# Eight-core two-layer adjacency kernel: attention rows of batches 1 to 3 broadcast through a DRAM scratch instead of on TensorE, with a new order of work

**Trace summary.** One profiled execution on the slowest core, in us unless ns is written; L12 is line 12 of the kernel. 1 busy time (PEld: TensorE's weight loads), 2 busy tenths in 40 slices (PEclk: granted clock), 3 DMA queues, 4 the chain that ended last, 5 costly groups with the idle time before them and its releaser, 6 DMA issues.

```text
span 171.8 us, 2781 instructions; the slowest of 8 cores (169.8 to 171.8 us)
## 1 busy us (share of the span) xinstructions
PE 162.8 (95%) x891; PEld 139.0 (81%) x891; DVE 123.6 (72%) x360; ACT 80.7 (47%) x163; POOL 35.4 (21%) x46
## 2 busy tenths in 40 slices
PE   6996987899989999999999999999999999999992
PEld 6994856779878888887888889988888989987881
DVE  1969959999999974767963966906860096599862
ACT  2647771979686366182111795042621250336400
POOL 1353552099950200060000130300000011000000
PEclk9999999999999999999999999999999999999999
DMA  4999980000000000000000000000000000030054
GB/s 137 266 300 240 346 286 19 2 0 0 4 0 0 2 4 0 0 0 0 4 0 0 0 2 0 6 0 0 0 4 0 0 0 0 0 126 2 2 198 166
DMA packets 4045, 9.08 MB, mean 53 GB/s; under 512 B 832, under 2 KB 1344, under 8 KB 4032
## 3 DMA queue, kind: packets, MB, share of 16 engines
q1 hardware_dynamic: 4032, 8.92, 16.5%
HBM read 6.82 MB, written 2.10 MB: 52 GB/s over the span
## 4 chain that ended last, share of the span: by engine, by line
PE 76%; DVE 13%; DMA 5%; issue 3%; ACT 2%; POOL 0%; DVEq 0%; POOLq 0%; ACTq 0%; SPq 0%
PE bank L648 18%; PE bank L649 18%; PE bank L650 18%; DMA x_res<-x_dram 5%; PE bank L770 4%; PE bank L771 4%; PE bank L665 4%; PE bank L653 2%; DVE z_term L1085 2%; PE bank L735 2%; PE bank L783 2%; DVE k_pos L1057 2%; DVE p_lo L1074 2%; DVE bn L997 1%; DVE wov_lo L965 1%
## 5 line engine op out<-in xcount | busy, mean ns | idle before, releaser
L1113 DVE SCALAR_TENSOR_TENSOR z_lo<-z_hi,bank 128x512 fp32r<-128x512 f32 x16 | 10.4, 682 | 13.8 <-ACT z_hi L463 13.8
L770 PE MATMUL bank<-z_hi 128*128 128x256 f32 x64 | 15.7, 285 | 0.0
L771 PE MATMUL bank<-z_hi,z_lo 128*128 128x256 f32 x64 | 15.5, 282 | 0.0
L463 ACT ACTIVATE z_hi<-bank 128x512 fp32r<-128x512 f32 x16 | 9.0, 598 | 13.8 <-PE bank L650 10.6
L1085 DVE SCALAR_TENSOR_TENSOR z_term<-c_row,col_v,bank 128x512 f32<-128x512 f32 x16 | 11.4, 741 | 4.8 <-ACT bank L416 4.8
L997 DVE BATCH_NORM_STATS2 bn<-x_res 128x6 f32<-128x512 f32 x16 | 10.7, 684 | 5.6 <-DMA x_res<-x_dram 5.5
L283 POOL TENSOR_TENSOR rstd<-var,minus_half 128x2 f32<-128x2 f32 x7 | 5.6, 794 | 38.8 <-DVE var L1007 38.8
L648 PE MATMUL bank<-ht_hi,lang_hi 128*128 128x512 f32 x32 | 13.0, 406 | 0.0
L648 PE MATMUL bank<-p_hi,ha_hi 128*128 128x512 f32 x32 | 13.0, 405 | 0.0
L648 PE MATMUL bank<-wov_hi,ht_hi 128*128 128x512 f32 x32 | 12.9, 403 | 0.0
L648 PE MATMUL bank<-ht_hi,grav_hi 128*128 128x512 f32 x32 | 12.7, 396 | 0.0
(11 more groups left out here) (147 smaller groups left out, 442.3 us busy)
## 6 DMA issues: line engine op xcount, KB each, us to landing
out_dram<-x_res SPq DMA_DIRECT2D x7, 256.0 KB, 2.6
x_res<-x_dram SPq DMA_DIRECT2D x3, 512.0 KB, 8.4
k_both<-w_vo_dram SPq DMA_DIRECT2D x2, 512.0 KB, 5.9
x_res<-w_vo_dram SPq DMA_DIRECT2D x2, 512.0 KB, 9.4
h<-w_lang_t_dram SPq DMA_DIRECT2D x2, 512.0 KB, 13.7
k_both<-w_grav_t_dram SPq DMA_DIRECT2D x2, 512.0 KB, 9.5
x_res<-x_dram SPq DMA_DIRECT2D x2, 256.0 KB, 3.1
ae_f<-adj_ext_dram SPq DMA_DIRECT2D x2, 129.0 KB, 3.9
```

Source lines behind the costliest of these rows:

```text
L463: act.activation(z_hi[:, e], z_bank[kind, i, e][:], ACT.Copy, scale=0.5).then_inc(s_zhi[kind], 1)
L770: pe.matmul(o, z_hi[:, e, m], z_hi[:, e, own], start=e == 0, stop=False)
L771: mm = pe.matmul(o, z_lo[:, e, m], z_hi[:, e, own], start=False, stop=e == NB - 1)
L1113: dve.scalar_tensor_tensor(out=z_lo[:, e], in0=z_hi[:, e].bitcast(fp32), scalar=-2.0, in1=z_bank[kind, i, e][:], op0=ALU.mult, op1=ALU.add ...
```

**Old kernel.**

| what | value |
|---|---|
| time, median of 3 runs | 174.65 us |
| profiled execution: its own time / span of its slowest core | 173.99 us / 171.8 us |
| PE busy | 162.8 us (95%) |
| DVE busy | 123.6 us (72%) |
| ACT busy | 80.7 us (47%) |
| POOL busy | 35.4 us (21%) |
| chain that ended last | PE 76%, DVE 13%, DMA 5%, issue 3% |

**Computes.**

```python
h = relu(layernorm(x))                                    # x: (32, 256, 512)
q = einsum('c,bcn->bn', wq, h);  k = einsum('c,bcn->bn', wk, h)
scores = q[:, None, :] + k[:, :, None]
scores = where(scores > 0, scores, 0.01 * scores)
att = softmax(scores, axis=-1)
agg = einsum('bcn,bmn->bcm', h, att)
x = x + relu(einsum('oc,bcm->bom', adj, agg) + bm[None, :, None])
h = relu(layernorm(x))                                    # second layer
# z_l, z_g, v from h (512x512 weights), K from two gram matrices, masked by adj
x = x + (K @ (h @ W_V.T)) @ W_O.T
```

**Modification.** For batches 1 to 3 the columns v, c and b (12 columns in one tile) are transposed once on TensorE, copied out of PSUM, written to a DRAM scratch, and read back by three DMAs that broadcast them to all partitions. 1/Z goes the same way with four columns. Batch 0 keeps the broadcast transposes. `p_low` and `z_part` read rows in SBUF instead of PSUM; `k_pos` is made by ScalarE; the bias and the two scalars come with the load of the adjacency matrix; 30 warm-up transposes stand in place of 41; and the lists of all engines and the banks are ordered anew.

```diff
+            def send_rows(n):
+                sp.wait_ge(s_rowout, n)
+                sp.dma_start(rows_sent[n], row_out[:, n % 2]).then_inc(s_rowsent, 16)
+            def fetch_v(n):
+                sp.wait_ge(s_rowsent, 16 * n)
+                if n >= 2:
+                    sp.wait_ge(s_plo, NB * (n - 1))
+                sp.dma_start(v_row[:, n % 2], rows_sent[n:n + 1, 0:NB].rearrange("a k p -> a (k p)").to_broadcast([128, N])
+                             ).then_inc(s_vin[n], 16)
+            def fetch_cb(n):
+                sp.wait_ge(s_rowsent, 16 * n)
+                sp.wait_ge(s_zsum, NB * n)
+                # c_row and b_row likewise, one DMA each
+            def send_rz(n):
+                sp.wait_ge(s_rzout, n)
+                sp.dma_start(rz_sent[n], rz_out[:, n % 2]).then_inc(s_rzsent, 16)
+            def fetch_rz(n):
+                # rz_row likewise
...
-            load_bm()
-            load_scalars()
+            send_rows(1)
+            fetch_cb(1)
+            fetch_v(1)
+            send_rz(1)
+            fetch_rz(1)
+            send_rows(2)
+            fetch_v(2)
+            fetch_cb(2)
+            send_rows(3)
+            fetch_v(3)
+            fetch_cb(3)
+            send_rz(2)
+            fetch_rz(2)
+            send_rz(3)
+            fetch_rz(3)
...
+            def rows_take(n):
+                act.wait_ge(s_ct, n)
+                if n >= 3:
+                    act.wait_ge(s_rowsent, 16 * (n - 2))
+                copy(row_out[:, n % 2], ct_bank[n][0:3 * NB, 0:128]).then_inc(s_rowout, 1)
...
+            def cols_transpose(n, *free):
+                ready(*free)
+                pe.wait_ge(s_cols, n + 1)
+                pe.wait_ge(s_colv, n + 1)
+                pe.transpose(ct_bank[n][0:3 * NB, 0:128], cols[:, n], ident[:]).then_inc(s_ct, 1)
+            def z_transpose(n, *free):
+                ready(*free)
+                pe.wait_ge(s_zinv, n + 1)
+                pe.transpose(zt_bank[n][0:NB, 0:128], z_inv[:, n], ident[:]).then_inc(s_zt, 1)
...
-            warm(41, bank[0])
+            warm(30, bank[0])
...
-            rz_to_row(0)
-            q_row(1, s_ovlo, 3)
-            wov_part(3, 2)
-            wov_part(3, 3)
-            k_row(1, s_rz, 1)
-            attend(0, 0, s_qmax, 2)
-            attend(0, 1, s_plo, 4)
-            adj_h(2, 0, s_halo, 7)
+            q_row(1, s_ovlo, 1)
+            wov_part(3, 0, s_brow, 1)
+            cols_transpose(1, s_qmax, 2)
+            rz_to_row(s_ovlo, 2)
+            attend(0, 0, s_rowout, 1)
+            wov_part(3, 1)
+            wov_part(3, 2)
+            adj_h(2, 0, s_halo, 6)
+            adj_h(2, 1, s_halo, 7)
+            wov_part(3, 3)
+            adj_h(2, 2, s_halo, 8)
+            adj_h(2, 3, s_ovlo, 3)
+            attend(0, 1, s_rz, 1)
+            z_transpose(1, s_halo, 5)
+            attend(1, 0, s_rzout, 1)
+            attend(1, 1, s_ovlo, 4)
...
+            z_part(1, 0)
+            z_part(1, 1)
+            z_part(1, 2)
+            z_part(1, 3)
             p_high(1, 0)
+            z_column(1)
             p_high(1, 1)
+            p_low(1, 0)
             p_high(1, 2)
             p_high(1, 3)
```

More of the change, by code:

```diff
@@ L98, in adjacency_two_layer_kernel @@
         bank = [ctx.enter_context(nc.psum_tensor(f"bank{j}", [128, 512], fp32)) for j in range(8)]
+        z_term = (kt_hi[:, 1].rearrange("p t n -> p (t n)"),
+                  kt_lo[:, 1].rearrange("p t n -> p (t n)"))
         k_rows = k_both[:].rearrange("p k b t n -> p (k b t n)").rearrange("p (a n) -> p a n", a=NB)
@@ new lines, in adjacency_two_layer_kernel @@
+        wov_bank = {1: bank[4], 0: bank[6], 2: bank[7], 3: bank[5]}
+        qt_bank = {0: bank[5], 1: bank[6], 2: bank[4], 3: bank[2]}
+        qr_bank = {0: bank[5]}
+        kr_bank = {0: bank[7]}
+        ct_bank = {1: bank[6], 2: bank[0], 3: bank[5]}
+        rz_bank = {0: bank[4]}
+        num_bank = {(0, 0): bank[6], (0, 1): bank[4], (1, 0): bank[3], (1, 1): bank[5], (2, 0): bank[1],
+                    (2, 1): bank[7], (3, 0): bank[2], (3, 1): bank[7]}
+        zt_bank = {1: bank[3], 2: bank[4], 3: bank[7]}
@@ L165, in adjacency_two_layer_kernel @@
         s_hahi, s_halo = sem("s_hahi"), sem("s_halo")
-        s_qtop, s_qt, s_qmax, s_arg = sem("s_qtop"), sem("s_qt"), sem("s_qmax"), sem("s_arg")
-        s_cols, s_kr, s_vexp, s_vrow = sem("s_cols"), sem("s_kr"), sem("s_vexp"), sem("s_vrow")
+        s_qtop, s_qt, s_qmax, s_arg, s_kpos = sem("s_qtop"), sem("s_qt"), sem("s_qmax"), sem("s_arg"), sem("s_kpos")
+        s_cols, s_kr, s_vrow = sem("s_cols"), sem("s_kr"), sem("s_vrow")
+        s_ct, s_rowout, s_rowsent = sem("s_ct"), sem("s_rowout"), sem("s_rowsent")
+        s_vin, s_cbin = [None] + [sem(f"s_vin{n}") for n in range(1, B)], [None] + [sem(f"s_cbin{n}") for n in range(1, B)]
+        s_zt, s_rzout, s_rzsent = sem("s_zt"), sem("s_rzout"), sem("s_rzsent")
+        s_rzin = [None] + [sem(f"s_rzin{n}") for n in range(1, B)]
         s_colv, s_qr, s_crow, s_brow = sem("s_colv"), sem("s_qr"), sem("s_crow"), sem("s_brow")
@@ L418, in rz_rows, with q_rows @@
[L418 to L422, removed]
+            def q_rows():
+                act.wait_ge(s_qr, 1)
+                act.activation(c_row[:], qr_bank[0][:], ACT.Exp, scale=1.0 - SLOPE).then_inc(s_crow, 1)
+                act.activation(b_row[:], qr_bank[0][:], ACT.Exp, scale=SLOPE).then_inc(s_brow, 1)
+            def rows_take(n):
[3 more added lines that the diff above has]
+                copy(row_out[:, n % 2], ct_bank[n][0:3 * NB, 0:128]).then_inc(s_rowout, 1)
@@ L425, in relu_bias, with rz_rows, rz_take @@
+            def rz_rows():
+                act.wait_ge(s_rzt, 1)
+                copy(rz_row[:, 0], rz_bank[0][:]).then_inc(s_rz, 1)
+            def rz_take(n):
+                act.wait_ge(s_zt, n)
+                if n >= 3:
+                    act.wait_ge(s_rzsent, 16 * (n - 2))
+                copy(rz_out[:, n % 2], zt_bank[n][0:NB, 0:128]).then_inc(s_rzout, 1)
             def relu_bias(n, o):
-                act.wait_ge(s_bm, 16)
+                act.wait_ge(s_aef[o], 16)
                 act.wait_ge(s_yn, CB * n + o + 1)
-                act.activation(num_bank[n, o][:], num_bank[n, o][:], ACT.Relu, bias=bm_col[:, o:o + 1]).then_inc(s_y, 1)
+                act.activation(num_bank[n, o][:], num_bank[n, o][:], ACT.Relu, bias=ae_f[:, o, CE:CE + 1]).then_inc(s_y, 1)
@@ L535, in _ @@
             wov_high(2)
+            weight_high(LANG, 1)
             h_make(2)
-            rz_rows(0)
+            weight_high(LANG, 2)
+            k_argument(1)
+            v_column(1)
             columns(1)
-            v_column(1)
+            rows_take(1)
             ha_high(1, 0)
-            h_high(2, 0)
-            v_exp(1)
             ha_high(1, 1)
-            weight_high(LANG, 0)
             ha_high(1, 2)
             ha_high(1, 3)
-            weight_high(LANG, 1)
-            weight_high(LANG, 2)
+            h_high(2, 0)
+            weight_high(LANG, 3)
             h_high(2, 1)
+            rz_rows()
+            weight_high(GRAV, 0)
+            weight_high(GRAV, 1)
+            relu_bias(0, 0)
+            weight_high(GRAV, 2)
             wov_high(3)
-            relu_bias(0, 0)
-            weight_high(GRAV, 0)
-            relu_bias(0, 1)
-            weight_high(LANG, 3)
             h_make(3)
-            q_rows(1)
+            rz_take(1)
             h_high(3, 0)
             h_high(3, 1)
+            relu_bias(0, 1)
+            relu_bias(1, 0)
+            columns(2)
+            relu_bias(1, 1)
             h2_make(0)
-            columns(2)
             ha_high(2, 0)
-            weight_high(GRAV, 1)
             ha_high(2, 1)
+            ht_high(0, 0)
+            k_argument(2)
+            v_column(2)
             ha_high(2, 2)
             ha_high(2, 3)
-            ht_high(0, 0)
-            rz_rows(1)
             ht_high(0, 1)
-            relu_bias(1, 0)
-            relu_bias(1, 1)
-            v_exp(2)
-            v_high(0, 0)
-            v_high(0, 1)
             h2_make(1)
-            v_column(2)
-            v_column(3)
-            columns(3)
+            rows_take(2)
             ht_high(1, 0)
             ht_high(1, 1)
+            weight_high(GRAV, 3)
+            columns(3)
+            k_argument(3)
             ha_high(3, 0)
-            gate_exps()
+            z_high(0, LANG, 0)
+            v_column(3)
+            v_high(0, 0)
+            rows_take(3)
             ha_high(3, 1)
@@ L617, in _ @@
             exponentials(0)
+            v_high(0, 2)
+            z_high(1, LANG, 0)
+            v_high(0, 3)
             exponentials(1)
@@ L620, in _ @@
             z_high(1, LANG, 2)
+            k_scaled(0)
             z_high(1, LANG, 3)
-            k_scaled(0)
+            kt_high(0)
+            lang_half(2)
             k_scaled(1)
-            kt_high(0)
-            kt_high(1)
             z_high(1, GRAV, 0)
             z_high(1, GRAV, 1)
```

(283 more changed lines are left out.)

439 lines of the change are left out of this document (157 added, 282 removed).

**Estimate beforehand.** TensorE, busy for 95% of the span, was taken to bound the kernel: 174.65 us, less 3.4 us of TensorE work, plus about 0.5 us of new waiting, gave 171.7 us, range 168.8 to 175.0.

**Outcome.** The kernel now needs 10.4% more time.

On the chip where the two kernels were first compared, the changed kernel takes 192.17 us (median of 7, 191.03 to 192.45) against 173.89 us (median of 7, 173.51 to 175.39): ratio 1.104, 95% interval 1.101 to 1.108. It is 10% slower. The profiled execution took 191.03 us, its slowest core 188.9 us.

A forecast was written before the change was run, and what follows sets the result against it.

The forecast's parts named there:

- the term for new waiting: TensorE waiting 1 to 2 us in batch 1, against some 4 us idle between 12 and 60 us; counted as about 0.5 us.
- The way to the slower side: Round trips twice the estimate, single DMA queue blocked, TensorE idle 3 us or more in batches 1 and 2 each: 177.5; slower 0.12.
- 3.4 us of TensorE work go: On TensorE, broadcast transposes worth 4.1 us go and six single transposes, 0.7 us, come in their place.
- two groups of transposes ahead of 48.6 us: Two groups of four broadcast transposes standing earlier on TensorE, 0.44 us each, counted within the 4.1 us that go.
- New waiting only behind the round trip, 1 to 2 us: TensorE waits 1 to 2 us for batch 1's attention tiles, since VectorE's four sums, about 3 us, stand ahead of them.
- The round trip takes about 6 us and is hidden: Transpose, copy, write and read back take some 6 us; for batches 2 and 3 over 15 us of work hides them.
- Rows in SBUF help VectorE a little: On VectorE, a z_term may fall somewhat below its 741 ns when all operands lie in SBUF.
- The shorter warm-up changes nothing: At the start, fewer warm-up transposes should change nothing, since the first matmuls wait for data.

**Why the prediction was wrong.**

The forecast was 171.7 us, from 3.4 us of TensorE work taken away and 0.5 us of new waiting. The kernel took 192.17.

**The main cause.** On the chip of the comparison one or two pairs of neighbouring cores ran at a granted clock of 0.81 from 38 us almost to the end, in seven of seven executions of the changed kernel; none of seven of the kernel before took long enough to have held one. In the profiled execution such a pair took 188.9 us and the slowest of the other cores 175.8, so this is 13 us of the 18 lost. It isn't the DRAM rows' traffic: with the read-backs cut from 256 to 8 KB, four of five executions still fell, at 191.4 to 192.3 us. A change in when TensorE works is enough to bring it on: on a chip where the kernel before also took 174 us, the kernel before, with nothing but an idle stretch of some 3 us put in near 31 us and a shorter start, fell in six of six (196.33 us). The changed kernel with its idle stretches filled fell there in two of four, so filling them doesn't prevent it, and which part of the change brings the low clock is not shown. And it isn't a property of the changed kernel alone: on two other chips the kernel before fell (191.50 us, eleven of eleven; 191.29, ten of eleven), while no core fell to 0.81 in the changed kernel on the second of these (176.97 us, six executions) or in three variants of it on the first (178.5 to 180.2 us, eighteen). What on those chips brings the kernel before down, at about 21 us in a variant of it, is open; and as each chip was measured in one session, the chip itself isn't separated from its state at that time.

**The step that failed.** The sum was made at the clock of the page before, 9 in all forty slices, and no way to the other side had the clock in it: a change of clock was put at nothing without a reason. What the runs showed in its place is a clock of 0.81 on one or two pairs of cores, worth 13 us. A 10% change of a kernel whose TensorE is busy 95% of the time can come from there alone.

**The part at full clock** failed too, in its direction: the term for new waiting, 0.5 us, was far too small. Without a low pair the changed kernel takes 176.3 to 179.8 us and the kernel before 173.3 to 175.4: about 1.5% slower (176.97 against 174.39 on the one chip that showed both, the latter a single execution), where 1.7% faster was forecast. In the profiled execution TensorE of core 0, the slowest at full clock (175.8 us), stood idle for 14.9 us; on the slowest core before it was 9.0. The way to the slower side had 177.5 us, but by round trips of twice the estimate; here they took 6.0 to 7.6 us against 6, so that its number lies near is luck. Step by step:

- *3.4 us of TensorE work go.* Less went, and most of it came back as idle time. TensorE before, core 2, and after, core 7, both at full clock, up to and beyond 60 us:

```profile
0.00:60.00 60.00, 54.34 (x303) 46.63 (x304) 52.34 (x144) 39.34 (x79) 27.72 (x35) 1.00 0.38 115
60.00:190.00 130.00, 108.47 (x589) 92.37 (x587) 71.26 (x217) 41.33 (x85) 7.72 (x11) 0.99 0.05 17
```

```profile
0.00:60.00 60.00, 51.40 (x276) 42.67 (x277) 49.30 (x134) 38.72 (x82) 30.94 (x38) 1.00 0.44 132
60.00:190.00 130.00, 108.42 (x575) 91.47 (x573) 73.70 (x222) 36.82 (x75) 5.98 (x9) 0.99 0.10 33
```

  (Columns: length; busy us and instructions of PE, PEld, DVE, ACT, POOL; granted clock; DMA share; GB/s.) Busy time fell by 3.0 us in all, but 1.05 of them are the eleven warm-up transposes (7.48 us before, 6.43 after), in whose place TensorE now waits 1.06 us for the same data. That leaves 2.0 us for the transposes, 1.4 less than forecast; this part stays unassigned, and a wait shorter than the overlap of two matmul records doesn't show. Idle time before 60 us rose from 5.7 to 8.6 us, which without the warm-up is 1.8 us of new waiting. The two cores end at 171.8 and 171.2 us: 0.6 us of the gain is left on a core that nothing else disturbs. The sum also took off 0.9 us for two groups of transposes ahead of 48.6 us, where by its own reading TensorE doesn't bound the kernel.

- *New waiting only behind the round trip, 1 to 2 us.* On core 7 it came ahead of it. TensorE is done with the work ahead of the q row of batch 1 at 27.0 us, where it was at 29.6, but the columns that the row is made of, VectorE's work, come only 1.5 us earlier (the row starts at 29.0, before at 30.5). And the single transpose of batch 1's columns was put in front of batch 0's attention matmuls, so these now wait for the chain from the q row over its maximum to the exponentials. After, core 7, waits of TensorE:

```profile
29.04 0.29 PE L710 MATMUL bank<-ident,q_top 128*128 128x128 f32 x1 [2.01 <-issue]
30.59 0.27 PE L772 MATMUL bank<-ident,cols 128*12 128x128 f32 x1 [0.40 <-ACT cols L443]
```

  The q row's wait was 0.9 us before and is 2.0 now. Just ahead of it, on VectorE, stands a sum over two rows in SBUF that took 1.80 us instead of 0.75 while GpSimd ran beside it; by estimate that is up to 1 us of this wait, which no run took away. A stretch at 1.2 GHz behind the gap goes with longer spans: on a chip where no core fell to 0.81, the cores with mean clocks of 0.97 and 0.98 took 174.6 and 173.5 us, those with 0.99 and above 171.2 to 173.3, and the time is that of the slowest of eight. On the slower cores of the first comparison waiting came behind the round trip as well, as the next two points show.

- *The round trip takes about 6 us and is hidden.* From the issue of the write to the first sum of batch 1 it took 6.0 us on core 2 and 7.6 us on core 0. On cores 2 and 7 it showed as no wait of TensorE. On core 0 VectorE stood idle for 2.1 us before the first sum, and so made the low tiles of batch 1 at the time when GpSimd had begun to run.

- *Rows in SBUF help VectorE a little.* They don't. The sums take 747 ns (741 before) where GpSimd doesn't run beside them, and three low tiles of batch 1 (`p_lo`) on core 0 rose to 1.37 us each (4.12 us for three; 2.08 on core 2, where GpSimd started later). TensorE of core 0 waited 2.6 us for them, at full clock, and that core ended at 175.8 us. Holding GpSimd back brought `p_lo` to 745 ns on all cores but no better time was measured: what else spreads the cores from 171 to 176 us is open.

- *The shorter warm-up changes nothing.* That was right for the time: with 41 put back the changed kernel took 177.48 us beside 176.97.

**What to carry to other kernels.**

Where TensorE bounds all eight cores, read the granted clock of every core first, and treat a full clock in the trace before as a fact of that chip and that order of work, not as given. A comparison on one chip can come out 10% one way and on another 7% the other; measure on several. Before operands are moved from PSUM to SBUF, look which instructions of GpSimd will run beside the VectorE instructions that then have two SBUF inputs. When work moves off the bounding engine through a longer path, look for new waits at the place where the path starts, not only where it ends.

**What the runs showed of the hardware.**

- A third clock level of 0.81 is granted to pairs of cores, (0,1), (2,3), (4,5) or (6,7), and in the traces kept it lasts almost to the end of the program once it begins. In the two kernels such a pair took 188 to 190 us, the other cores 170 to 178. Its price is less than the clock's ratio: on one core 128x512 matmuls started every 0.227 us before the fall and every 0.263 us after it, 16% more, where 1.00 to 0.81 would be 23%.
- Half clock (1.2 GHz) behind an idle stretch is neither enough for the 0.81 nor needed: three cores that had it never fell, and in the variant of the kernel before with the shorter start both cores of the low pair stood at 1.00 until they fell at about 21 us.
- Which program falls differs from chip to chip, each measured in one session: on one chip 0 of 7 executions of the kernel before and 6 of 6 of its variant with idle time; on two others 21 of 22 of the kernel before, and 0 of 30 of the changed kernel and three variants of it.
- An idle stretch of about 2 us on TensorE was followed, on some cores, by some microseconds at 1.2 GHz (a granted clock of 0.57 over 29 to 33 us on one core, 1.00 throughout on another after an idle stretch just as long).
- A VectorE instruction with two SBUF row operands took 1.37 us instead of 0.70, and another 1.80 us instead of 0.75, while GpSimd ran its own on 128x512 tiles.
